# Post-norm transformer on 8 cores: the first layer's attention reordered (pair 2's rotation on VectorE, later FFN pieces, heads in other PSUM banks)

### Which function is being tuned?

```python
# layer 0 attention: 16 heads, 128 + 64 dimensions for q and k, 128 for v
q = rmsnorm(x @ Wqa) @ Wqb                 # q_nope 128, q_pe 64
kv = rmsnorm(ckv) @ Wkvb                   # ckv and k_pe from x @ Wkva
q_pe = q_pe * cos + rotate_half(q_pe) * sin
attn = softmax(causal(q @ k.T * scale))
x = layernorm(x + (attn @ v).reshape(...) @ Wo)
# layer 0 FFN: ternary weights, one scale for each of three matrices
scale = mean(abs(w)) + 1e-8
w = clip(round(w / scale), -1, 1) * scale
x = layernorm(x + (silu(x @ up.T) * (x @ gate.T)) @ down.T)
```

### What was edited?

DVE instead of POOL rotates pair 2, in four steps in slots 3, 4, 5 and 7 (`vector_pair0`); POOL begins with pair 3. DVE's second half of pair 1 moves from slot 3 to slot 2. The three magnitude sums move from slots 3 to 5 to slots 9, 12 and 13, the scales to slot 14, the ternary pieces to slots 16 to 24. Heads 9, 11 and 13 go to bank 7 and head 10 to bank 5 instead of bank 2. ACT copies inverses ahead of the probabilities and of `project_high0`, and heads in bank 5 ahead of the probabilities. `fold_q(3)` moves from slot 10 to 8, the `fold_v` from slots 8, 12, 16 to 12, 16, 22. On SP, the swap of pair 3 and the loads of `head_w0(3)` and `y` come ahead of the FFN weights. The semaphore `s_rope_out` now counts pair 2 from DVE.

```diff
+VECTOR_PAIR0 = 2
+VECTOR_PAIR_AT0 = (3, 4, 5, 7)
 HEAD_SLOTS0 = (1, 1, 2, 4, 6, 8, 10, 12, 14, 16, 18, 20)
-COPY_SLOTS0 = (1, 1, 3, 4, 6, 8, 10, 12, 14, 16, 18, 20)
-HEAD_BANKS0 = (0, 1, 2, 4, 7, 5, 7, 5, 5, 2, 2, 2, 5, 2, 5, 5)
-HIGH_AT0 = {4: 2, 7: 3, 11: 4, 15: 5, 19: 6, 23: 7}
-FOLD_Q_AT0 = {3: (2, 7), 10: (3, 5)}
-WQ_HIGH_AT0 = {4: 2, 11: 3}
-WQ_LOW_AT0 = {4: 2, 12: 3}
-FOLD_V_AT0 = {8: 1, 12: 2, 16: 3}
-MAGNITUDES_AT0 = {3: 0, 4: 1, 5: 2}
-SUMS_SLOT0 = 6
-TERNARY_AT0 = (8, 10, 12, 15, 16, 18, 21)
+COPY_SLOTS0 = (1, 1, 2, 4, 6, 8, 10, 12, 14, 16, 18, 20)
+HEAD_BANKS0 = (0, 1, 2, 4, 7, 5, 7, 5, 5, 7, 5, 7, 5, 7, 5, 5)
+HIGH_AT0 = {6: 2, 8: 3, 11: 4, 15: 5, 19: 6, 23: 7}
+FOLD_Q_AT0 = {3: (2, 7), 8: (3, 5)}
+WQ_HIGH_AT0 = {3: 2, 10: 3}
+WQ_LOW_AT0 = {5: 2, 11: 3}
+FOLD_V_AT0 = {12: 1, 16: 2, 22: 3}
+MAGNITUDES_AT0 = {9: 0, 12: 1, 13: 2}
+SUMS_SLOT0 = 14
+TERNARY_AT0 = (16, 17, 18, 20, 21, 22, 24)
...
             swap_halves(2)
+            head_pe_w0(3)
+            swap_halves(3)
+            head_w0(3)
+            sp.dma_start(y[:], ins["x"]).then_inc(s_y, 16)
             for m in range(3):
                 sp.dma_start(wraw[:, :, bass.ts(m, PIECE)], ins["ffn0"][:, :, bass.ts(m, PIECE)]).then_inc(s_ff0raw[m], 16)
-            swap_halves(3)
-            sp.dma_start(y[:], ins["x"]).then_inc(s_y, 16)
-            head_pe_w0(3)
-            head_w0(3)
             for t, n in ((sel, "sel"), (subw, "subw"), (outb, "outb"), (bqk, "bqk"), (vb, "vb")):
                 sp.dma_start(t[:], ins[n]).then_inc(s_small1, 16)
             for k, n in enumerate(("lamq", "lamk")):
                 sp.dma_start(lamraw[:, k], ins[n]).then_inc(s_small1, 16)
+            swap_halves(4)
             head_vo_w0(2)
-            swap_halves(4)
             swap_halves(5)
...
-            for pair in range(2, NH0 // 2):
+            for pair in range(VECTOR_PAIR0 + 1, NH0 // 2):
...
+                if pair == VECTOR_PAIR0 + 1:
+                    pool.wait_ge(s_rope_out, 1)
                 nc.gpsimd.tensor_tensor(q_[64:128], q_[64:128], w_, ALU.add).then_inc(s_rope_out, 1)
                 pool.wait_ge(a0.projhi, pair - 1)
-                if pair == 2:
-                    pool.wait_ge(a0.projlo, 2)
+                if pair == VECTOR_PAIR0 + 1:
+                    pool.wait_ge(a0.projlo, pair)
...
-                    if HEAD_BANKS0[s] == 2:
-                        pe.wait_ge(a0.exp, n)
+                    if HEAD_BANKS0[s] == 7 and n >= 8:
+                        pe.wait_ge(a0.rcopy, n // 4 - 1)
...
+                if q < QUADS0 - 1:
+                    pe.wait_ge(a0.projread, heads0_in(7, 4 * q + 9))
...
+                if n == 2:
+                    first_high0(0, 1)
+                if quad_due(n, 7) is not None:
+                    inverses_copy0(quad_due(n, 7))
+                beside = [s for s in heads_at0(n, COPY_SLOTS0) if n >= 4 and HEAD_BANKS0[s] == 5]
+                for s in beside:
+                    project_copy0(s)
                 if n - 2 >= 0:
                     probs_copy0(n - 2)
+                for s in heads_at0(n, COPY_SLOTS0):
+                    if s not in beside:
+                        project_copy0(s)
...
-                if quad_due(n, 7) is not None:
-                    inverses_copy0(quad_due(n, 7))
...
+            def vector_pair0(step):
+
+                block, half = divmod(VECTOR_PAIR0, 2)
+                at = block % 2, slice(2 * half, 2 * half + 2)
+                q_, w_ = qf[:, VECTOR_PAIR0 % 4], swp[64:128, VECTOR_PAIR0 % 3]
+                if step == 0:
+                    dve.wait_ge(s_swapped[VECTOR_PAIR0 % 2], 32 * (VECTOR_PAIR0 // 2) + 32)
+                    nc.vector.tensor_tensor(w_, w_, sinq[64:128, :].unsqueeze(1).broadcast_to([64, 2, S]), ALU.mult).then_inc(s_rope_first, 1)
+                elif step == 1:
+                    nc.vector.tensor_tensor(q_[64:128], q_[64:128], cosq[64:128, :].unsqueeze(1).broadcast_to([64, 2, S]),
+                                            ALU.mult).then_inc(s_rope_first, 1)
+                elif step == 2:
+                    dve.wait_ge(s_rope_first, 14)
+                    nc.vector.tensor_tensor(q_[64:128], q_[64:128], w_, ALU.add).then_inc(s_rope_out, 1)
+                else:
+                    dve.wait_ge(a0.projhi, 1)
+                    dve.wait_ge(a0.projlo, 2)
+                    nc.vector.tensor_tensor(ql0[:, at[0], at[1]], q_, r(qh0[:, at[0], at[1]]), ALU.subtract).then_inc(a0.projlo, 1)
...
+                    wq_rope(2)
                 if quad_due(n, 5) is not None:
                     inverse0(quad_due(n, 5))
                 if quad_due(n, 10) is not None:
@@ -1842,15 +1872,15 @@
                 if n - 2 >= 0 and n % 2 == 0:
                     probs_copy0(n - 2)
                 if n == 2:
-                    wq_rope(2)
                     first_low(0, 1)
-                if n == 3:
                     first_sines(1, 1)
                     first_cosines(1, 1)
                     first_sums(1, 1, 11)
                 if n == 4:
                     first_low(1, 1)
-                if n == 10:
+                if n in VECTOR_PAIR_AT0:
+                    vector_pair0(VECTOR_PAIR_AT0.index(n))
+                if n == 9:
```

### Where does the old version spend its time?

How to read it: one execution, slowest core, us unless ns; L and a number is a source line. 1 busy time by engine, 2 the same in 40 slices (tenths; PEclk the granted TensorE clock), 3 DMA queues, 4 the chain that set the end, 5 groups by cost and what they waited for, 6 DMA issues and landing times.

```text
span 341.4 us, 6178 instructions; the slowest of 8 cores (337.0 to 341.4 us)
## 1 busy us (share of the span) xinstructions
PE 301.9 (88%) x2208; PEld 257.5 (75%) x2208; DVE 219.8 (64%) x392; ACT 198.2 (58%) x486; POOL 190.3 (56%) x198
## 2 busy tenths in 40 slices
PE   8799846899698997998989987779999999888992
PEld 8676734788586886887878977568888888677881
DVE  1779954439536644434386987979868767674472
ACT  3566467644647465554446658475767747864371
POOL 0300738408283748996144718997877647785142
PEclk9999995999899999999999999989999999999995
DMA  6864767340121010001824430311200202000000
GB/s 160 237 196 117 188 214 193 116 109 2 42 68 31 2 33 1 2 3 40 331 56 130 93 94 8 112 30 39 63 0 0 63 0 56 9 1 2 2 0 31
DMA packets 13886, 24.53 MB, mean 72 GB/s; under 512 B 1952, under 2 KB 9248, under 8 KB 13728
## 3 DMA queue, kind: packets, MB, share of 16 engines
q1 hardware_dynamic: 13856, 24.14, 24.9%
HBM read 22.04 MB, written 0.26 MB: 65 GB/s over the span
## 4 chain that ended last, share of the span: by engine, by line
PE 70%; DVE 10%; ACT 8%; issue 5%; POOL 2%; DMA 2%; SPq 1%; ACTq 0%; POOLq 0%; DVEq 0%
PE ps L928 63%; PE ps L1065 4%; DMA rawk<-in_w0k 2%; PE ps L1251 1%; ACT fjunk L1464 1%; DVE qf L1799 1%; DVE swp L1795 1%; PE ps L1273 1%; DVE qf L1786 1%; POOL fhl L569 1%; DVE yo L1986 1%; SPq L763 1%; PE ps L514 1%; ACT wqh L1385 1%; ACT fsig L647 1%
## 5 line engine op out<-in xcount | busy, mean ns | idle before, releaser
L1737 DVE TENSOR_REDUCE negm<-ps 128x2 f32<-128x1024 f32 (+3 forms) x32 | 26.3, 822 | 37.2 <-PE ps L928 37.1
L845 POOL TENSOR_TENSOR swp<-swp,sinq 64x1024 f32<-64x1024 f32 x6 | 14.8, 2464 | 45.9 <-DMA swp<-qf 45.9
L1422 ACT ACTIVATE E<-ps,negm 128x512 f32<-128x512 f32 (+3 forms) x64 | 33.1, 528 | 1.9 <-DVE negm L1737 1.5
L928 PE MATMUL ps<-kTh,qh 128*128 128x256 f32 (+2 forms) x64 | 24.6, 384 | 7.2 <-ACT E L1422 7.2
L853 POOL TENSOR_TENSOR ql<-qf,qh 128x1024 fp32r<-128x1024 f32 x6 | 14.2, 2360 | 18.4 <-ACT qh L1440 18.4
L1065 PE MATMUL ps<-ident,E 128*128 128x128 f32 x160 | 23.4, 279 | 0.9 <-ACT qf L1433 0.9
L928 PE MATMUL ps<-pT,c 128*64 128x128 f32 x320 | 21.0, 277 | 3.3 <-DVE oT L1758 3.3
L928 PE MATMUL ps<-v,pT 128*128 128x256 f32 x96 | 23.4, 379 | 0.0
L928 PEld LDWEIGHTS ps<-pT,c 128*64 128x64 f32 x320 | 17.5, 137 | 6.2 <-issue 5.8
L1449 ACT ACTIVATE pT<-ps 128x512 f32<-128x512 f32 (+1 forms) x16 | 8.8, 547 | 22.4 <-PE ps L1065 22.4
L928 PE MATMUL ps<-kTh,ql 128*128 128x256 f32 (+2 forms) x64 | 21.1, 329 | 0.0
(11 more groups left out here) (255 smaller groups left out, 1018.9 us busy)
## 6 DMA issues: line engine op xcount, KB each, us to landing
raw<-in_w1qkv SPq DMA_DIRECT2D x16, 256.0 KB, 3.6
wraw<-in_ffn SPq DMA_DIRECT2D x3, 1024.0 KB, 10.9
wraw<-in_ffn SPq DMA_DIRECT2D x1, 3072.0 KB, 12.5
rawqn<-in_w0qn SPq DMA_DIRECT2D x4, 512.0 KB, 5.4
rawo<-in_w0o SPq DMA_DIRECT2D x4, 512.0 KB, 5.9
wo<-in_w1o SPq DMA_DIRECT2D x4, 512.0 KB, 5.2
swp<-qf SPq DMA_DIRECT2D x12, 128.0 KB, 2.4
rawpe<-in_w0pe SPq DMA_DIRECT2D x4, 256.0 KB, 6.2
```

Source lines behind the costliest of these rows:

```text
L845: nc.gpsimd.tensor_tensor(w_, w_, sinq[64:128, :].unsqueeze(1).broadcast_to([64, 2, S]), ALU.mult).then_inc(s_rope_mul, 1)
L928: return nc.tensor.matmul(o, l, rr, start=start, stop=stop)
L1422: last = nc.scalar.activation(E0[:, n % 2, j, 0:kw(i)], o[:, 0:kw(i)], ACT.Exp, bias=negm[:, n % 4, j:j + 1], accum_out=lsum[:, n % 8, j:j ...
L1737: nc.vector.tensor_reduce(negm[:, n % 4, :], o[:, :, 0:kw(unit0(n)[1])], axis=AX.X, op=ALU.max, negate=True).then_inc(a0.negmax, 1)
```

### How fast was the old version?

| | us |
|---|---|
| median of 3 runs (lowest to highest) | 343.64 (342.85 to 344.14) |
| span of the profiled execution, its slowest core, 5 | 341.4 |
| spans of all cores in it | 337.0 to 341.4 |
| PE busy in that span | 301.9 (88%) |
| DVE, ACT, POOL busy | 219.8, 198.2, 190.3 |
| first layer's attention on PE, from slot 0's scores to the FFN's first product | 27.6 to 169.2 |

### Faster or slower?

The kernel now needs 2.5% less time.

The changed kernel takes **335.66 us** in the median (334.45 to 336.38, 4 runs) against 343.89 for the kernel before on the same chip (342.85 to 346.92, 4 runs): a ratio of **0.9746, 95% interval 0.9694 to 0.9798**. The forecast was 333.0 with a range of 327.8 to 339.0. The longest core's span went from 341.4 to 333.6 us, 7.8 less where 10.6 were forecast. All ratios here rest on undisturbed executions; for two kernels (ternary moved, high later) these were only two and three, so their times stand for less, and their rows are read from an undisturbed core.

A forecast was written before the change was run, and what follows sets the result against it. PE, busy 88% of the span, was taken as the bound, so only its waits and low clock pay. Removing 19.8 us and adding 9.2 nets 10.6 less: 333.0 us from a 343.64 median, range 327.8 to 339.0.

The forecast's parts named there:

- inverses first: ACT copying inverses first removes 1.9 of the 3.3 us that PE waits for DVE's scaled output.
- low clock after it: After PE's 4.0 us wait in front of head 8, the lower clock costs 1.4 us more.
- POOL meets more of DVE's steps: Rival: step 2, `wq_low(2)` and step 3 each held behind a POOL operation, 5 us more, 338.0; chance 0.16.
- (1): Sign: DVE does pair 1's second half in three operations of 0.69 us at 37 to 39.
- (2): Sign: POOL's first rotation comes near 46 us instead of 36.5.
- (4): Sign: PE waits 1.5 us for DVE in front of unit 8's scores.
- (5): Sign: no waits in front of heads 9, 11 and 13.
- (7): Sign: one wait for the scaled output is left, in the tail.
- the two readings of the port: DVE beside POOL: reduced shared rate, head 8 at 51.4, or first comer holds it per instruction, 50.1 (taken).
- (3): Sign: `wq_low(2)` takes about 3.5 us from 46.5; PE waits 4 us before head 8, then granted clock under 1.
- the prediction's rival for that case: `wq_low(2)` comes ahead of POOL: 14.4 us less in all, 329.2; chance 0.18.
- (6): Sign: a wait of 2 us in slot 22 for `yacc`, from slot 21's ternary piece meeting POOL twice.

The follow-up runs named there:

- ternary moved: Changed kernel with `wq_low(2)` in slot 4 and ternary pieces in slots 16, 17, 20, 21, 24, 25, 26: 333.1 us, 0.9678 of the kernel before.
- high later: Ternary moved plus pair 2's third rotation step in slot 6, POOL held until it, ACT's high parts of pairs 4 and 5 one slot later: 332.5 us, 0.9657.
- e2: Changed kernel with `wq_low(2)` in slot 4 instead of slot 5: 329.76 us, 0.9594 of the kernel before.
- e8: Changed kernel with ACT's copies of inverses back at the end of their slots: 341.35 us, 0.9934 of the kernel before.
- e1: Changed kernel with POOL's first product of pair 3 waiting for `wq_low(2)`: 331.47 us, 0.9632 of the kernel before.
- e3: Changed kernel with heads 9, 10, 11 and 13 back in bank 2, waiting for the exponential: 338.87 us, 0.9849 of the kernel before.
- e9: Changed kernel with everything it does to the first eight slots undone; banks, inverses first, later folds and ternary slots kept: 336.21 us, 0.9780 of the kernel before.
- e4: Changed kernel with pair 2's rotation back on POOL: 335.73 us, 0.9754 of the kernel before.
- e7: Changed kernel with magnitude sums back in slots 3, 4, 5 and their loads ahead of pair 3's loads and swap: 335.72 us, 0.9777 of the kernel before.

### Why was the prediction right, and where it missed?

Its sum was 19.8 us removed, 9.2 added. With what was measured:

| step | forecast | measured |
|---|---|---|
| waits for exponentials and head copies in slots 4 to 6 | -9.2 | -9.2 |
| waits in front of heads in bank 2 | -4.7 | -4.7 |
| inverses first | -1.9 | -1.9 |
| low clock of before | -4.0 | -4.0 |
| head 8 waits for `wq_low(2)` | +4.0 | +6.6 |
| low clock after it | +1.4 | +2.5 |
| unit 8's scores wait for step 3 | +1.5 | +1.6 |
| slot 13, `wvo` | +0.3 | 0 |
| late ternary pieces | +2.0 in slot 22 | +1.1 in slot 24, +1.0 in slot 21 (half of it theirs) |
| net | -10.6 | -7.0 |

The rows with a minus are what the kernel before lost on its longest core; they count as measured because no such wait is left in their places and the granted clock is 1.00 in each stretch read from 62 to 170 us; what is low between 44 and 62 us is the row of +2.5.
The measured net is within 1 us of the span's 7.8 and 1.2 of the medians' 8.2. The measured 335.66 us lie halfway between the forecast's 333.0 and the 338.0 of its rival "POOL meets more of DVE's steps": of the two meetings that it adds, step 2's came and step 3's did not.

**Right.** (1) Pair 1's second half in operations of 0.69 us. (2) POOL's first rotation at 45.66, "near 46". (4) 1.57 us in front of unit 8's scores; the trace names the exponential, but step 3 ended at 61.07 + 1.22 = 62.29, 0.15 us ahead of the scores, as far as in e2 (57.12 and 57.27), and in e8 the same 1.57 us carry the name of DVE's `ql`. (5) No waits in front of heads 9, 11 and 13. (7) One wait of 1.39 us for the scaled output in the tail, beside the new one of slot 24. The bound of 1.2 us for a 64x1024 operation on DVE was 1.22. Of the two readings of the port, the one taken was right: the first comer keeps it.

**The step that failed** is (3), in "DVE then copies probabilities (0.6), does pair 1's last low part (0.6), step 1 (1.2), a maximum and an inverse (0.5) and step 2 (1.2)". Rounded down four times: the rows at 42.38 and 46.04 are 3.66 us apart, where the text has 2.9 (copy and low part take 0.69 each, step 1 takes 1.22, and the maximum and the inverse 0.69 and 0.20, together 0.96 to the next start, where the text has 0.5). Step 2 thus came at 46.04 and not 45.3, and POOL came at 45.66 and not 46.1: 0.4 us ahead of step 2, not 0.4 ahead of `wq_low(2)`. Two instructions were held and not one. The text had priced this ("If POOL is 1 us earlier, step 2 is blocked as well and PE waits about 7"; measured 6.6) and put it among the rivals at 0.16. A race that close should have had no favourite: three outcomes at 1.6, 4.0 and 7 us, within 1 us of arrival. e1 and e2 take the meeting away and gain 4.2 and 5.9 us (3.9 and 5.2 by the ratios); the prediction's rival for that case stood at 329.2, and e2 measured 329.76.

**Mis-sized.** The low clock after the wait: 1.4 was read after 2.9 us of idleness, the stall was 6.6, and it cost 2.5. The 1.4 also belonged to one core. In the kernel before head 11 waited 1.5 to 2.9 us, core by core, and only on core 5, the longest, did its first product take 0.76 us; on core 6 it took 0.52 and on the other six 0.47 or 0.48.

**(6) missed; the size was luck.** By the prediction's own sign, a wait for `yacc` in slot 22, it is missing. Two smaller waits in other slots happen to add up to the same 2 us. The piece of slot 21 ran from 118.13 to 119.35 and POOL's pair 7 began at 119.79, 0.4 us later: no meeting. The pieces of slots 18 and 22 met it instead. For slot 22, DVE on core 2:
```profile
122.48 2.30 DVE L1845 TENSOR_SCALAR ftmp<-wraw,ffabs 128x512 bf16<-128x512 f32 x1
124.81 2.76 DVE L1847 SCALAR_TENSOR_TENSOR wdn<-wraw,ffscale,ftmp 128x512 fp32r<-128x512 f32 x1
```
1.2 us of work took 5.1, the scaled output came only at 128.10, and slot 24 waited 1.12 us [the row at 128.92 above]. The wait of 1.02 us in slot 21 (the row at 116.28) came by another way than late maxima. Unit 19's maxima were done at 112.55, but its exponentials stand on ACT behind pair 6's high part, for which ACT waited 3.31 us for POOL and which began only at 114.48; they ended at 116.24. The piece of slot 18 had made POOL's last two operations 2.58 and 2.71 us long instead of 2.37, which is some half of the wait; the other half is the place in ACT's queue, as in e3 and e8. The forecast had let slot 18's meeting pass as free, and that ACT's order makes a wait is another of its own signs of being wrong.

**What the runs add to the forecast.** It ascribed 4.9 of its 10.6 us to the first eight slots and 5.7 to the rest. e9 gives some 1.2 and 7.6, and the table by measured terms 1.1 (9.2 + 2.6 - 6.6 - 2.5 - 1.6) and 5.9. Pair 2 on DVE alone (e4) and the magnitudes alone (e7) are worth nothing, as each swaps one stall for another while the port is contended. The prediction treated the inverses' place as 1.9 us by itself; e8 shows it as the condition under which bank 7 pays. What stays open is how the 7.6 us of the late part divide: no run undid e3's and e8's edits together, and none the folds' moves or ACT's order by itself.

### What carries over to other kernels?

When two engines share a port, put their arrivals on one time line from full durations, and if they fall within 1 us of each other, price every order and look for the cheap edit that decides it: here one slot number was worth 5.9 us (5.2 by the ratios). An engine that waits in its queue for a slow partner delays everything behind it, so what others wait for (copies that free a bank, exponentials, scaled weights) goes ahead of that wait, and what nobody waits for goes into a slot without one. Undo the parts of a change together as well as singly: two undone parts that each show nothing, or show more than the whole, are coupled.

### What did the hardware show beyond the forecast?

- Operations with one tensor source in SBUF (and a scalar for each partition) are held too: a ternary piece's `TENSOR_SCALAR` of 0.43 us alone (118.13) took 2.30 beside POOL (122.48 above).
- How little the held operation has to do did not matter. In the changed kernel a `TENSOR_TENSOR` of one element in each partition took 2.36 us, where it took 0.16 in the kernel before. It came 0.05 us behind an operation of POOL's that ran from 95.17 to 97.55. A lower rate could not make so much of so little: this is a wait for the end of the other's operation.
- 64x1024 in fp32 takes 1.22 us on DVE and 2.37 on POOL; 64x512 on DVE takes 0.69.
- An idle TensorE can come back slow, and the length of the last wait alone does not say whether. After 6.61 us 20 products took 2.21 us for 1.31, after 2.81 they took 2.40 (e8), and after 2.75 a head and six transposes took 3.6 for 2.0 (e1). After 0.54 (e2) and after 2.56 (head 13, e8) nothing was lost, but core 2 of e8 was slow after 1.95; after 3.32 (e2) the first four products were fast and only those from 58.28 on slow. In the profiled execution of e3 the eight cores waited 1.28 to 2.78 us at the same place: after 2.78 core 6 was slow from the first product, after 2.72 core 1 only from the fifth, the others not at all. Since the slowest core sets the time, such a wait must be priced with the low clock.

The row of that small operation, on DVE, core 2:
```profile
95.22 2.36 DVE L1741 TENSOR_TENSOR ffscale<-ffscale 128x1 f32<-128x1 f32 x1
```
